# Both softmax maxima of a slot in one VectorE instruction, on eight cores

## What was changed

One `tensor_reduce` reads both banks of a slot (128 x 2 x 512) and writes both maxima. TensorE signals `scores` once per slot, behind its last matmul, instead of once behind the last matmul of each bank. ScalarE waits once per slot, for both maxima, ahead of its two exponentials. The arithmetic is the same.

```diff
         def maximum(i):
-            for n in range(2):
-                dve.wait_ge(scores, 2 * i + n + 1)
-                nc.vector.tensor_reduce(neg_max[:, i % E1, n:n + 1], psA[i % 2][:, n], axis=AX_X, op=ALU.max, negate=True).then_inc(max_done, 1)
+            dve.wait_ge(scores, i + 1)
+            nc.vector.tensor_reduce(neg_max[:, i % E1], psA[i % 2][:], axis=AX_X, op=ALU.max, negate=True).then_inc(max_done, 1)
...
         def high_m(use, psM_=psM[:]):
-            wait(act, scores, 2 * QT * (k - KB + 1))
+            wait(act, scores, QT * (k - KB + 1))
...
         def exps(i):
             wait(act, probs_T, i - E1 + 1)
             if i >= E2:
                 act.wait_ge(*mixed(i - E2))
+            act.wait_ge(max_done, i + 1)
             for n, e in enumerate((e1[:, i % E1], e2[:, i % E2])):
-                act.wait_ge(max_done, 2 * i + n + 1)
                 nc.scalar.activation(e, psA[i % 2][:, n], ACT.Exp, bias=neg_max[:, i % E1, n:n + 1],
                                      accum_out=sums[:, i % E1, n:n + 1]).then_inc(exp_done, 1)
...
         def score(i):
                     last = nc.tensor.matmul(psA[i % 2][:, softmax], q[rows, n, at], k[rows, n], start=step == 0, stop=step == 2)
-                    if step == 2:
-                        last.then_inc(scores, 1)
+            last.then_inc(scores, 1)
```

## The program it belongs to

```python
x = x + 0.5 * ffn(layernorm(x), Wg, Wu, Wd)
x = x + attn(layernorm(x), ...)
x = x + 0.5 * ffn(layernorm(x), Wg, Wu, Wd)

# attn: H = 16 heads, D = 64, per sequence S = 512, E = 128
Q = einsum('bse,hec->bhsc', X, Wq) + bq     # 2*D wide, two halves Q1, Q2
K = einsum('bse,hec->bhsc', X, Wk) + bk     # likewise K1, K2
V = einsum('bse,hed->bhsd', X, Wv) + bv
A1 = einsum('bhqd,bhkd->bhqk', Q1, K1) / sqrt(D)
A2 = einsum('bhqd,bhkd->bhqk', Q2, K2) / sqrt(D)
P = softmax(A1) - lam * softmax(A2)
O = einsum('bhqk,bhkd->bhqd', P, V)
Y = concat(O) @ Wo + bo                     # then a layer norm with gamma, beta, times 0.2
```

## Baseline

| | |
|---|---|
| time, median of 3 | 325.17 us |
| span of the profiled execution | 322.4 us |
| spans of the eight cores | 321.4 to 322.4 us |
| TensorE busy | 303.2 us (94%) |
| VectorE busy | 262.6 us (81%), 499 instructions |
| ScalarE busy | 256.9 us (80%) |
| GpSimd busy | 220.6 us (68%) |
| maxima (L640) | 128 instructions, 81.7 us |
| exponentials (L836) | 128 instructions, 87.6 us |
| granted TensorE clock | 1.0 on all cores |

### Profiler output for the unedited kernel

How to read it: one execution, slowest core, us unless ns; L and a number is a source line. 1 busy time by engine, 2 the same in 40 slices (tenths; PEclk the granted TensorE clock), 3 DMA queues, 4 the chain that set the end, 5 groups by cost and what they waited for, 6 DMA issues and landing times.

```text
span 322.4 us, 5760 instructions; the slowest of 8 cores (321.4 to 322.4 us)
## 1 busy us (share of the span) xinstructions
PE 303.2 (94%) x1916; PEld 213.8 (66%) x1916; DVE 262.6 (81%) x499; ACT 256.9 (80%) x574; POOL 220.6 (68%) x207
## 2 busy tenths in 40 slices
PE   8999999999899899999889989899998999999995
PEld 8688788887556565555455555456557788888884
DVE  3896888986799999999999999898877666666663
ACT  2878888885589998999989999998873577777752
POOL 2545777794079899999999999989942435555510
PEclk9999999999999999999999999999999999999999
DMA  5585756430000020000110000000000003233001
GB/s 156 172 207 145 190 157 157 142 95 6 0 0 4 0 100 1 2 0 2 44 58 0 2 0 3 1 2 0 2 0 3 1 2 98 98 98 100 0 0 34
DMA packets 21535, 16.77 MB, mean 52 GB/s; under 512 B 3289, under 2 KB 17410, under 8 KB 21506
## 3 DMA queue, kind: packets, MB, share of 16 engines
q1 hardware_dynamic: 21506, 16.41, 18.1%
HBM read 16.14 MB, written 0.26 MB: 51 GB/s over the span
## 4 chain that ended last, share of the span: by engine, by line
PE 58%; DVE 18%; POOL 11%; ACT 8%; issue 3%; DVEq 0%; POOLq 0%; ACTq 0%
PE psA L35 9%; PE psA L36 8%; PE psA L39 8%; DVE neg_max L640 8%; PE psA L1025 5%; PE psT L35 5%; PE psT L39 5%; PE psT L36 5%; ACT e L836 4%; POOL e L479 3%; PE psO L1059 3%; DVE e L647 3%; POOL e L473 3%; PE psT L902 2%; POOL e L475 2%
## 5 line engine op out<-in xcount | busy, mean ns | idle before, releaser
L836 ACT ACTIVATE e<-psA,neg_max 128x512 f32<-128x512 f32 x128 | 87.6, 700 | 6.2 <-DVE neg_max L640 5.2
L640 DVE TENSOR_REDUCE neg_max<-psA 128x1 f32<-128x512 f32 x128 | 81.7, 678 | 4.4 <-PE psA L1025 4.1
L572 DVE TENSOR_TENSOR e<-psA,e 128x512 f32<-128x512 f32 (+1 forms) x68 | 44.8, 659 | 33.2 <-PE psA L39 27.7
L479 POOL TENSOR_TENSOR e<-e 128x512 f32<-128x512 f32 x48 | 64.1, 1336 | 5.6
L774 ACT ACTIVATE e<-psA 128x512 f32<-128x512 f32 (+1 forms) x68 | 38.9, 572 | 25.3 <-PE psA L39 23.3
L473 POOL TENSOR_SCALAR e<-e,recips 128x512 f32<-128x512 f32 x48 | 40.2, 837 | 11.5 <-DVE recips L644 11.2
L451 POOL TENSOR_TENSOR wd_lo<-raw_d,wd_hi 128x512 fp32r<-128x512 f32 x15 | 20.3, 1356 | 31.7 <-ACT wd_hi L758 31.7
L1025 PEld LDWEIGHTS psA<-k_hi,q_hi 64*128 64x128 f32 x128 | 12.0, 183 | 41.1 <-ACT e L836 30.2
L843 ACT ACTIVATE room<-psT 128x512 f32<-128x512 f32 x60 | 37.0, 617 | 2.3 <-PE psT L1047 2.2
L1025 PE MATMUL psA<-k_hi,q_hi 64*128 64x512 f32 x128 | 31.9, 494 | 5.6 <-ACT e L836 5.2
L1059 PE MATMUL psO<-room,v_sb 128*64 128x512 f32 x112 | 29.5, 615 | 3.4 <-DVE wqk_lo L663 3.4
(11 more groups left out here) (195 smaller groups left out, 734.8 us busy)
## 6 DMA issues: line engine op xcount, KB each, us to landing
raw_g<-in_L_ffn_Wg_dram SPq DMA_DIRECT2D x16, 256.0 KB, 3.0
raw_u<-in_L_ffn_Wu_dram SPq DMA_DIRECT2D x16, 256.0 KB, 3.5
raw_d<-in_L_ffn_Wd_dram SPq DMA_DIRECT2D x16, 256.0 KB, 4.2
room<-in_L_attn_Wq_dram SPq DMA_DIRECT2D x4, 256.0 KB, 6.7
room<-in_L_attn_Wk_dram SPq DMA_DIRECT2D x4, 256.0 KB, 6.9
room<-in_L_attn_Wv_dram SPq DMA_DIRECT2D x2, 256.0 KB, 5.3
room<-in_L_attn_Wo_dram SPq DMA_DIRECT2D x2, 256.0 KB, 5.4
x_a<-in_L_attn_X_dram SPq DMA_DIRECT2D x2, 128.0 KB, 2.8
```

Source lines behind the costliest of these rows:

```text
L479: nc.gpsimd.tensor_tensor(e1[:, i % E1], e1[:, i % E1], e2[:, i % E2], ALU.add).then_inc(probs_pool, 1)
L572: nc.vector.tensor_tensor(hid[:, g % 2, at], psU[g % 2][:, at], gate[:, g % 2, at], ALU.mult).then_inc(hid_done, 1)
L640: nc.vector.tensor_reduce(neg_max[:, i % E1, n:n + 1], psA[i % 2][:, n], axis=AX_X, op=ALU.max, negate=True).then_inc(max_done, 1)
L836: nc.scalar.activation(e, psA[i % 2][:, n], ACT.Exp, bias=neg_max[:, i % E1, n:n + 1], accum_out=sums[:, i % E1, n:n + 1]).then_inc(exp_do ...
```

## On the chip

Run time went up by 1.6%.

The kernel after takes 329.91 us (median of 4), the one before 324.93 us beside it; each of the two medians includes one execution in the chip's slower state, and without these they are 329.89 and 324.69 us. That is 5.2 us more, a ratio of 1.0161, 95% interval 1.0143 to 1.0179.

What follows compares the result with a forecast made beforehand. The prediction held that no single engine bounds the attention stage, the chain of waits passing between engines. Its terms, -1.5 + 3, gave about 1.5 us more: 326.7 us, likely between 321.5 and 333.

Steps and rivals of the forecast that it cites:

- VectorE's relief: Attention's softmax slots: 64 VectorE instructions fewer, 0.05 to 0.1 us saved per slot, 1 to 2 us reaching the end.
- the first exponential's later start: Attention's softmax slots: the first exponential, no longer under the second maximum, is ready about 0.55 us later; 3 us lost.
- the term for the wait: Cost of the first exponential waiting for both maxima: if 0.05 us of slip per slot survives, 3 us are lost.
- The slip that survives where there is one: Slots at 150.80 and 155.80: exponential slips by some 0.25 to 0.35 us, part of a slip being absorbed.
- nothing slips: Slot at 152.49: ScalarE was busy with other work until 154.71, so its exponential would not slip.
- The next scores wait for TensorE's other work.: Reason for absorbing part of a slip: TensorE's other work holds up the next scores; no separate size given.
- GpSimd has slots in reserve: Reason for absorbing part of a slip: GpSimd has slots in reserve; no separate size given.
- sit ready before VectorE reads them: Reason for absorbing part of a slip: next scores are ready before VectorE reads them; no separate size given.
- The late signal of the scores: Where VectorE waits for scores, the exponential starts a last matmul, 0.2 us, later too.
- The rival: VectorE, fullest engine in most stretches, has its relief count in full: 5 us less, 320 us; no separate chance given.

## Afterwards

### Why the prediction had the direction right and the size wrong

The prediction weighed two terms: VectorE's relief by one instruction instead of two (1.5 us gained at the end) against the first exponential's later start (3 us lost), and forecast 1.5 us more. Measured: 5.2 us more, a ratio of 1.0161.

**What causes the outcome.** The first exponential of a slot waits for both maxima. With that wait alone added to the kernel before, and the two maxima left as two instructions, it took 331.31 us against 324.55, 6.8 us slower (interval of the ratio 1.0187 to 1.0228). Between 100 and 230 us ScalarE waited for maxima 23 times, 8.2 us in all, where it had been 8 times and 3.9 us; in the kernel with the full change it is 24 times and 8.7 us.

**VectorE's relief was sized right, in part by luck.** The prediction put a slot's saving at 0.05 to 0.1 us and 1 to 2 us at the end. The profile has 78 us for 64 merged instructions (1216 ns each), against some 1.27 us from the start to the end of a pair. With everything changed but the merge the kernel stood at 1.0204 of before, with the merge at 1.0161: 1.4 us gained. But the saving was read off the overlap of the two instructions, and an overlap is time that the pair already does without; the saving is the pair less the single instruction, 1.27 - 1.216 = 0.06 us. With the 0.67 us written there the overlap is 0.06 us, not 0.07; with the median of 0.677 us it is 0.07. That overlap and saving come out nearly alike is luck. The 1.4 us were also measured with the exponential waiting for both maxima, where a shorter maximum lets it start sooner too. The Trainium skill, page "VectorE: DVE Perf Modes", section "The TRN2 errata — SBUF-src ops pay a fixed extra latency per instruction", gives PSUM-source work 120 cycles and one per element at 0.96 GHz; by an estimate from it a maximum over 512 would take 658 ns and one over 1024 1192 ns. The traces agree to 3%: medians of 678 and 1215 ns. Two maxima in a row overlap (1.27 us for the pair, 1.36 us if they did not), so the fixed part isn't saved in full.

**The missed step is the term for the wait.** It was put at 0.05 us of surviving slip per slot, 3 us over 64 slots, and no row stood behind the 0.05. It measured 6.8 us, or 0.11 us per slot. Two things in it were off:

- *The slip that survives where there is one.* The prediction saw 0.25 to 0.35 us of slip in two slots of the trace, both even-numbered: their maxima come right behind the low part of a projection on VectorE, and ScalarE takes the maximum at once. The change made in the 32 even slots alone cost 4.8 us, 0.15 us a slot with the merge's gain already taken off, so about half of such a slip reached the end. Most of a slip was expected to be absorbed.
- *The slots where "nothing slips".* The slot read so was an odd one. The change made in the odd slots alone cost 2.1 us. Over 100 to 230 us ScalarE then waited 8 times, 5.1 us in all, for the merged maxima of odd slots; in the kernel before, all of its 8 waits for maxima were in even slots.

The reasons given for the absorbing can be held against the waits. They show where room was short; how much each adds to the 6.8 us is not shown.

- *"The next scores wait for TensorE's other work."* Over 100 to 230 us of the kernel before, which is some 56 slots, the scores' weight loads were released by an exponential 35 times:

```profile
PEld psA L1025 <- ACT e L836: 27.9, 35, 1.5
```

  So in most slots the exponential is the last thing that the next scores but one wait for. That alone does not make TensorE idle, since a weight load can wait under other matmuls: the matmuls of the scores themselves waited 14 times, 4.8 us. In the kernel with the full change it is 20 times and 7.0 us.
- *"GpSimd has slots in reserve."* GpSimd was busy for 28.9 of 30 us between 130 and 160 us. The reciprocals come behind the exponentials, and GpSimd's scaling behind them: its waits for reciprocals rose from 2.2 to 6.4 us.
- *The scores "sit ready before VectorE reads them".* VectorE waited more for scores: 5.0 us against 3.2. Its busy time over attention fell from 142.4 to 139.2 us while the stage grew from 149.6 to 155.3.

**The late signal of the scores costs nothing.** The prediction counted 0.2 us of later start where VectorE waits for scores. With the scores signalled once per slot, and nothing else changed, the ratio is 1.0004 (0.9994 to 1.0014).

**The rival** was that the relief of the fullest engine counts in full, 320 us. The Trainium skill, page "Perfetto Trace Analysis", section "Identifying the Most-Contended Engine", says to optimize the engine of highest occupancy first. By occupancy that was VectorE here (29.4 of 30 us between 130 and 160 us), and it did get less work, which by itself paid 1.4 us. But ScalarE and GpSimd stood within 1 us of it in that stretch and TensorE within 1.3, and here the time rose by 5.2 us: the measurement decides against the rule for this change, since the exponential's later start cost more than the relief gave.

**How the slip travels** is settled in part. Merging in the even slots alone, whose maxima follow the low part of a projection on VectorE, took 4.8 us; in the odd slots alone 2.1 us; in both 5.2 us, less than the sum, so the delays of the two kinds of slots overlap. The chain of the kernel after passes between 160 and 207 us again and again through the high part of a projection on ScalarE, its low part on VectorE, maxima and exponential, in even slots, once in 4.55 us:

```profile
182.25 0.71 ACT q_hi L822
...
182.98 0.75 DVE q_lo L630
183.74 1.14 DVE neg_max L639
...
184.98 0.61 ACT e L835
...
186.80 0.71 ACT k_hi L822
```

  Taking the copy out of that ring on ScalarE gave nothing back (330.82 us), and in that run TensorE's transposes waited for the late copies. So the ring was read in the trace and fits the even slots' share, but is not shown to be the only path, nor to be the one that costs the odd slots their 2.1 us. What is shown is that the wait is the cause; the path of its delay to the end stays open.

### What to carry to other kernels

Where two results feed a pipelined consumer one by one, merging them into one instruction also delays the first. Price the two apart: the fixed part saved (here 0.06 us per slot, 1.4 us at the end) and the delay of the consumer (0.25 to 0.35 us in the slots where it slips, 6.8 us at the end). Before crediting slack against the delay, look up in the waits of the kernel before how often the consumer's own consumers are released by it. Here that was 35 times in some 56 slots, and about half of the slip of an even slot came through, far more than a guess of 0.05 us.

Here three engines were within 1 us of each other in 30 and fed one another, and a lighter load on the fullest did not pay for latency added to the chain that runs through all of them.

### What was not expected of the hardware

Dropping 64 semaphore signals of TensorE, and with them the first maximum's start ahead of the slot's last matmul, changed nothing: 324.63 against 324.55 us. One maximum over 1024 elements in two banks takes 1215 ns, where one over 512 in one bank takes 678: the further 512 elements, in another bank, add 537 ns. But two separate maxima in a row take 1.27 us and not 1.36, so one instruction for both saves only 0.06 us.
